# Removing ScalarE's drain behind score steps, an extra signal behind a step's first exponential, and VectorE's loop written out

### What is the reference?

```python
def _L0_xattn_ref(input_q, input_k, wq, wk, wv):
    ...
    q = (input_q @ wq).reshape(B, LQ, N_HEADS, D_K).transpose(0, 2, 1, 3)
    k = (input_k @ wk).reshape(B, LK, N_HEADS, D_K).transpose(0, 2, 1, 3)
    v = (input_k @ wv).reshape(B, LK, N_HEADS, D_V_HEAD).transpose(0, 2, 1, 3)
    attn = jnp.einsum('bhqd,bhkd->bhqk', q, k) / jnp.sqrt(jnp.float32(D_K))
    attn = jax.nn.softmax(attn, axis=-1)
    out = jnp.einsum('bhqk,bhkd->bhqd', attn, v)
...
x = x + _L0_xattn_ref(_layernorm(x, axis=-1), ctx_1024, L0_xattn_wq, L0_xattn_wk, L0_xattn_wv)
```

### Which lines change?

The drain and `scores_read` are gone. TensorE waits for `probs_ready` (raised by a step's second exponential) wherever it waited for `scores_read`, except for key group 0, which waits for a new signal of step 1's first exponential; key group 1 waits for the second. As TensorE counts `probs_ready` now, VectorE no longer sets it back at the end of a loop body, and its twelve loop bodies are written out.

```diff
     def wide(slot, first_pair, half, nt):
-        pe.wait_ge(s["scores_read"], n("scores_read"))
+        pe.wait_ge(s["even_ready"], n("even_ready", HALF))
         for q in range(HALF):
+            if q == 1:
+                pe.wait_ge(s["probs_ready"], n("probs_ready"))
             if q == 2:
                 output_turned()
             if q >= 2:
                 pe.wait_ge(s["k_kept"], n("k_kept"))
             key_group(slot, first_pair + q, nt)
-        pe.wait_ge(s["scores_read"], n("scores_read"))
+        pe.wait_ge(s["probs_ready"], n("probs_ready"))
         value_group(slot, half, nt)
...
     def exponentials(slot, t, nt, between=None):
         act.wait_ge(s["max_ready"], n("max_ready"))
-        exponential(slot, t, 0, nt)
+        exponential(slot, t, 0, nt).then_inc(s["even_ready"], 1)
         if between is not None:
             keep_keys(between, CHUNK_TILES)
         exponential(slot, t, 1, nt).then_inc(s["probs_ready"], 1)
-        act.drain().then_inc(s["scores_read"], 1)
...
-    looped = ("scores_full", "dve", "probs_ready", "v_full", "out_full", "acc_added", "rescaled")
-    n.restart(dv, s, *looped)
-    with dv.Fori(0, (N_FULL - 2) // 2):
+    for _ in range((N_FULL - 2) // 2):
         chunk(0, 2)
         chunk(1, 2)
-        n.restart(dv, s, *looped)
```

More of the change, by code:

```diff
@@ L475, in first_chunk @@
             value_group(0, half, nt, FIRST_BANK + half)
-        pe.wait_ge(s["scores_read"], n("scores_read", 3))
+        pe.wait_ge(s["probs_ready"], n("probs_ready", 3))
         for t in (4, 5):
@@ L489, in first_chunk @@
             key_group(1, p, CHUNK_TILES, FIRST_BANK)
-        pe.wait_ge(s["scores_read"], n("scores_read", 2))
+        pe.wait_ge(s["even_ready"], n("even_ready", STEPS - 2))
+        pe.wait_ge(s["probs_ready"], n("probs_ready", 2))
         value_group(1, 0, CHUNK_TILES)
```

### Where does the old version spend its time?

How to read it: one execution, slowest core, us unless ns; L and a number is a source line. 1 busy time by engine, 2 the same in 40 slices (tenths; PEclk the granted TensorE clock), 3 DMA queues, 4 the chain that set the end, 5 groups by cost and what they waited for, 6 DMA issues and landing times.

```text
span 976.3 us, 31089 instructions
## 1 busy us (share of the span) xinstructions
PE 944.2 (97%) x13321; PEld 709.1 (73%) x13321; DVE 707.8 (72%) x900; ACT 587.4 (60%) x1404; POOL 411.2 (42%) x478
## 2 busy tenths in 40 slices
PE   6999999999999999999999999988989999999998
PEld 5666666666666666666666666667978877889998
DVE  3788888888888888888888888865025654467886
ACT  5676666666676666666667666642236664336664
POOL 2454455544555554554454544430113331513332
PEclk9999999999999999999999999999999999999999
DMA  6010001000000000000000100019938999408992
GB/s 232 24 25 25 25 24 25 24 24 25 24 24 24 25 24 24 11 17 25 24 24 24 25 24 3 4 58 405 301 127 265 284 274 311 173 2 286 322 338 96
DMA packets 78551, 98.07 MB, mean 100 GB/s; under 512 B 21584, under 2 KB 56928, under 8 KB 78432
## 3 DMA queue, kind: packets, MB, share of 16 engines
q1 hardware_dynamic: 77344, 94.67, 30.3%
q10 hardware_dynamic: 1088, 1.57, 0.4%
HBM read 95.68 MB, written 0.13 MB: 98 GB/s over the span
## 4 chain that ended last, share of the span: by engine, by line
PE 68%; ACT 11%; DVE 10%; issue 4%; ACTq 3%; POOL 2%; DMA 1%; DVEq 0%; SPq 0%; POOLq 0%
PE ps L352 29%; PE ps L394 10%; PE ps L361 7%; PE ps L1591 6%; ACT probs L572 6%; DVE x_peak L667 5%; PE ps L404 4%; ACTq L583 3%; PE ps L1067 3%; PE ps L1608 2%; PE ps L1612 2%; PE ps L1609 2%; ACT x_pr L1233 1%; DVE c1T_lo L1271 1%; DVE x_negc L1277 1%
## 5 line engine op out<-in xcount | busy, mean ns | idle before, releaser
L572 ACT ACTIVATE probs<-ps,x_peak 128x512 f32<-128x512 f32 (+1 forms) x400 | 269.7, 678 | 173.8 <-DVE x_peak L667 155.3
L667 DVE TENSOR_REDUCE x_peak<-ps 128x2 f32<-128x1024 f32 (+1 forms) x200 | 240.4, 1204 | 58.5 <-PE ps L394 56.2
L686 DVE STREAM_TRANSPOSE probsT<-probs 128x1024 f32<-128x1024 f32 (+1 forms) x200 | 225.6, 1182 | 3.5 <-ACT probs L572 3.5
L394 PE MATMUL ps<-keys,qT 64*32 64x512 f32 (+1 forms) x3200 | 223.2, 584 | 1.3 <-ACT keys L559 0.8
L860 POOL TENSOR_SCALAR vals<-vals_t,x_side 128x512 f32<-128x512 f32 (+1 forms) x100 | 152.8, 1540 | 122.3 <-PEq L412 122.3
L352 PE MATMUL ps<-ctxT_hi,wk_hi 128*128 128x512 f32 (+1 forms) x400 | 165.3, 413 | 5.7 <-ACTq L583 4.8
L404 PEld LDWEIGHTS ps<-probsT,vals 64*32 64x32 f32 x6144 | 112.8, 106 | 72.3 <-issue 71.8
L352 PE MATMUL ps<-ctxT_lo,wk_hi 128*128 128x512 f32 (+1 forms) x400 | 155.5, 389 | 0.0
L352 PE MATMUL ps<-ctxT_hi,wk_lo 128*128 128x512 f32 (+1 forms) x400 | 155.3, 388 | 0.0
L559 ACT COPY keys<-ps 128x512 f32<-128x512 f32 (+1 forms) x200 | 115.3, 577 | 35.8 <-PE ps L352 30.4
L352 PEld LDWEIGHTS ps<-ctxT_hi,wk_hi 128*128 128x128 f32 x400 | 75.3, 188 | 78.5 <-ACTq L583 46.5
(11 more groups left out here) (255 smaller groups left out, 1322.7 us busy)
## 6 DMA issues: line engine op xcount, KB each, us to landing
m_w<-in_m_w SPq DMA_DIRECT2D x32, 1024.0 KB, 7.6
ctx_raw<-in_ctxT SPq DMA_DIRECT2D x24, 512.0 KB, 4.1
ctx_two<-in_ctxT SPq DMA_DIRECT2D x24, 512.0 KB, 4.2
ctx_one<-in_ctx SPq DMA_DIRECT2D x24, 512.0 KB, 5.3
x_shrinkT<-x_shrink SPq DMA_DIRECT2D x384, 1.0 KB, 1.7
f_h1T<-in_f_h1T SPq DMA_DIRECT2D x1, 4096.0 KB, 18.1
f_h2T<-in_f_h2T SPq DMA_DIRECT2D x1, 4096.0 KB, 27.8
m_shared_w<-in_m_sw SPq DMA_DIRECT2D x2, 1024.0 KB, 7.8
```

The lines of the kernel that those rows point to most:

```text
L394: i = pe.matmul(m.ps[32 * j:32 * (j + 1), SCORE_BANKS[t % HALF] + odd, 0:nt * P], m.qT[rows, 4 * group + j, qs], m.keys[rows, 4 * group + ...
L572: return act.activation(m.probs[t % HALF][:, odd, 0:nt * P], m.ps[:, SCORE_BANKS[t % HALF] + odd, 0:nt * P], ACT.Exp, bias=m.peak[slot][:, ...
L667: dv.tensor_reduce(m.peak[slot][:, 1, cs, t % HALF], m.ps[:, bank:bank + 2, 0:nt * P], AX.X, ALU.min).then_inc(s["dve" if t == STEPS - 1 e ...
L686: i = dv.transpose(m.probsT[slot][:, cs, 0:4 * nt, t % HALF * 32:t % HALF * 32 + 32], m.probs[t % HALF][:, :, 0:nt * P].rearrange("p c (b ...
```

### What were the times without the change?

| what | value |
|---|---|
| median of 3 runs | 977.97 us |
| profiled execution | 978.08 us, span 976.3 us |
| TensorE matmul busy | 944.2 us (97%) |
| VectorE busy | 707.8 us (72%) |
| ScalarE busy | 587.4 us (60%) |
| GpSimd busy | 411.2 us (42%) |
| mean granted TensorE clock | 0.996 |
| share of line 583 (the drain) in the chain that ended last | 3% |

### What did the forecast say?

TensorE was taken to bound the first stage, with two small waits in each unit; about 0.3 us gained in each of 47 units is 14 us, 978 - 14 = 964 us, with 957 to 973 holding it 8 times in 10.

### What happened to the run time?

The kernel now needs 1.5% less time.

The changed kernel takes 961.81 us (median of 4 runs, 961.50 to 962.61) against 977.76 us for the kernel before on the same chip: a ratio of 0.9849, 95% interval 0.9836 to 0.9862, or 16 us less. Its profiled execution took 962.61 us, with a span of 960.8 us.

The account below looks back on a forecast made before the run.

Parts of the forecast that it names:

- ScalarE's drains held back the copy that key group 2 waits for: First stage: key group 2 waits for ScalarE's copy of group 0, behind step 3's first exponential; this wait sets the sum.
- A drain costs 0.18 us: On ScalarE, step 2's to step 3's first exponential: 1.56 us, of which two exponentials of 0.69 fill 1.38.
- Key group 0 starts 0.1 to 0.4 us earlier: On TensorE, released by step 1's first exponential before step 3's scores are through; alone, lost again at key group 2.
- Key group 2 comes 0.18 to 0.32 us earlier: Step 3's exponential, the copy and key group 2 move forward; up to 0.4 us with two drains in series on ScalarE.
- 0.3 us in each of 47 units, 14 us: The sum over the first stage's units: about 0.3 us gained in each of 47, 978 - 14 = 964 us.
- VectorE's written-out program brings next to nothing: VectorE's loop ends were on no wait of TensorE's, so writing them out should bring next to nothing.
- The strongest way to the other side: Fetching VectorE's written-out program delays its reductions 0.5 us in each of 47 units: about 987 us; slower given 0.05.

### Why was the prediction right, and where its sum was off?

The prediction was 964 us, with 957 to 973 as its range; 961.8 us was measured, 16 us less than before. The kernel got faster because ScalarE's drains, 0.21 us each and three in series, no longer hold back a copy that TensorE waits for. In each unit of the stage TensorE computes the scores of steps 0 to 3 and then key groups 0 to 3; key group 0 waits for step 1's exponentials, and key group 2 for ScalarE's copy of group 0, which stands behind step 3's first exponential. Point by point:

- **Main cause: ScalarE's drains held back the copy that key group 2 waits for.** The prediction put the sum there, and it is shown. With the drains removed alone, the release of key group 0 left late, the kernel took 965.05 us against 976.09 us on that chip. With key group 0 released early and every drain back in full, it took 976.99 us against 977.23 us: no gain at all. A single drain put back right ahead of step 3's exponentials cost about 6 us of the gain (967.95 us, ratio 0.9915 where all drains removed give 0.9849); one behind them did not bring the wait for the copy back (964.38 us).
- **A drain costs 0.18 us, as two exponentials of 0.69 us fill 1.38.** Mis-sized a little: two exponentials follow each other within 1.35 us. A step's second exponential and the next step's first stood 0.88 us apart with the drain and 0.67 us without: 0.21 us. A drain that signals nobody leaves 0.85 us. The rows show what is lost: without a drain the next exponential starts 0.10 us ahead of the end of the accumulator read before it (304.10 against 304.20), with the drain 0.11 us behind it (310.96 against 310.85). A drain gives up this overlap, with as much again on top. The Trainium skill's page "ScalarE: Activation LUTs", in its section "What ACT_TABLE_LOAD costs", says that back-to-back activations overlap by about 93 ns. The trace has an overlap of that size, 0.10 us, but between an accumulator read and the next exponential; the two exponentials themselves overlap by 0.01 us (303.43 + 0.68 against 304.10).
- **Key group 0 starts 0.1 to 0.4 us earlier, and that alone would be lost at key group 2.** Right: it started 0.15 us earlier in a chunk's second unit (1.20 us behind the scores before, 1.05 after), and with all drains in place the early release moved the wait from key group 0 to key group 2 and the time not at all. Once the drains are gone it is worth something: with the late release key group 0 started 1.12 us behind the scores instead of 1.05 (the traces show this; the intervals of the two times overlap). The early release seems to pay only when the removed drains have cleared key group 2.
- **Key group 2 comes 0.18 to 0.32 us earlier in the unit that was looked at, up to 0.4 in some.** Right in size: in a chunk's second unit (half 1) it came 4.10 to 4.11 us behind step 3's scores before and 3.80 to 3.82 after, in its first unit (half 0) 4.17 to 4.19 and, with one exception, 3.78 to 3.79. This leaves out 8 of the 22 half 1 units before and 11 after: all of the former and eight of the latter held the pause told at the end of this section.
- **0.3 us in each of 47 units, 14 us.** This term was mis-sized in both directions. Over the long middle of the stage 12.0 us were gained from one key group 0 to the one 44 units later and the groups behind it, 0.27 us a unit. The opening, up to the third whole unit, gained 3.1 us by itself, of which the sum had about 0.6 us, for two units: there ScalarE's exponentials and drains made up 13.4% and 6.1% of the chain of waits before (30 to 80 us; 8.3% and 5.2% from 300 to 366 us), and a unit went from 12.80 to 12.11 us. That the weighted parts there cover only the two tail tiles, so that TensorE has less to do between the scores, is the likely reason and was only argued. The two errors partly cancel; that the total came within 2 us of the forecast is in part luck.
- **VectorE's written-out program brings next to nothing.** Right: by itself 976.53 us against 976.85 us. The strongest way to the other side, a fetch that delays its reductions, did not happen; its busy time in the stage stayed at 474.5 us.

What stays open is why about every fourth unit gains little. In these units TensorE's weight loader stood still by itself amid step 3's scores, and it did so in both kernels: from 40 to 640 us eight pauses of over 0.3 us stood there before (0.33 to 0.66 us) and eight after (0.42 to 0.65 us). With a pause of 0.65 us in the kernel after, a unit took 13.23 us from value group (the matmuls behind the key groups) to value group where its neighbours took 12.46 and 12.50; with one of 0.66 us in the kernel before it took 13.22 us and its neighbours 12.85. So before, part of the pause fell into a wait that was there anyway. In both traces each of these pauses ended 2.3 to 2.8 us after a transfer of the instruction queue q8 had begun; most transfers of that queue were followed by no such pause, and whether they cause it was not tried.

### What carries over to other kernels?

When a consumer has two waits in a row on the same producer, price the last one: relaxing the first only moves the idle time to the second, and the pair is worth relaxing when the producer itself comes sooner. A drain is not only a signal: here it also took the overlap between neighbouring instructions, 0.10 us of its 0.21. So count it on the engine that executes it, and count only those that stand ahead of the instruction somebody waits for. A weight loader's idle time put down to a semaphore is a wait only if that semaphore came last; look up when its releaser really ended.

### What did the hardware show that was not expected?

- A drain of ScalarE that raises a semaphore took 0.03 us more of ScalarE's time than one that raises none (0.88 against 0.85 us from exponential to exponential). Over three drains in series and some 47 units that was worth 3 to 4 us of this kernel: with the signal it took 976.99 us, as long as the kernel before on that chip, and without it 972.98 us, 0.4% less than the kernel before on its own.
- The same single drain, one in four, made 967.95 us right ahead of step 3's exponentials and 964.38 us behind them.
